# Expert weights read once: ScalarE rounds each loaded piece into the high copy

**Profiler page.** The page is one execution under the profiler, slowest core; times in us unless marked ns, Lnnn a source line. Parts: engine busy times, 40 slices in busy tenths (PEclk is TensorE's granted clock), DMA queues, the critical chain, the costliest instruction groups (busy, mean ns, idle before and its releaser), DMA issues.

```text
span 400.2 us, 8025 instructions
## 1 busy us (share of the span) xinstructions
PE 350.3 (88%) x2174; PEld 262.5 (66%) x2195; DVE 221.0 (55%) x589; ACT 147.9 (37%) x296; POOL 199.4 (50%) x284
## 2 busy tenths in 40 slices
PE   3799999999997987968899669999999999999940
PEld 3588889888886876844566446666666666666630
DVE  1876776767779777544768404444444444444420
ACT  1135455454444443222533214333433344334410
POOL 7836658568474678862177732333333333333330
PEclk9999999999998898557999959999999999999995
DMA  6915577583856465452257433333333333333226
GB/s 192 369 29 158 151 242 222 164 248 94 260 165 188 159 187 160 158 160 67 40 123 185 122 66 51 59 53 56 55 62 54 53 53 53 53 53 53 40 29 220
DMA packets 38819, 49.06 MB, mean 123 GB/s; under 512 B 4614, under 2 KB 29549, under 8 KB 38765
## 3 DMA queue, kind: packets, MB, share of 16 engines
q0 software_dynamic: 15728, 21.96, 25.6%
q1 hardware_dynamic: 22709, 26.75, 22.0%
q10 hardware_dynamic: 360, 0.08, 0.1%
HBM read 35.98 MB, written 14.90 MB: 127 GB/s over the span
## 4 chain that ended last, share of the span: by engine, by line
PE 53%; DMA 14%; POOL 12%; issue 7%; DVE 7%; SPq 3%; ACT 1%; POOLq 0%; DVEq 0%; ACTq 0%
PE score_banks L943 8%; PE score_banks L949 7%; PE score_banks L945 7%; POOL sorted_rows L487 7%; DMA wh_sb<-in_L_ffn_W_dram 4%; PE bank L943 4%; PE bank L945 4%; PE bank L949 4%; PE bank L918 3%; PE bank L968 3%; DMA accumulator<-probsT,ids 3%; PE score_banks L836 3%; PE bank L932 2%; DMA w_piece<-in_L_ffn_W_dram 2%; PE bank L801 2%
## 5 line engine op out<-in xcount | busy, mean ns | idle before, releaser
L496 POOL DMA_INDIRECT accumulator<-probsT,ids x39 | 61.0, 1565 | 123.2 <-ACT probsT L742 116.1
L1319 DVE TENSOR_TENSOR small_area<-bank,hTh 128x512 bf16<-128x512 f32 x39 | 27.0, 691 | 83.8 <-ACT hTh L733 83.8
L943 PE MATMUL score_banks<-wh_sb,xTh 128*128 x156 | 57.1, 448 | 1.3 <-DVE small_area L1307 1.2
L707 ACT COPY probsT<-bank 128x512 f32<-128x512 f32 (+1 forms) x50 | 28.7, 575 | 67.8 <-PE bank L901 51.7
L949 PE MATMUL score_banks<-wh_sb,small_area 128*128 x156 | 48.9, 394 | 0.0
L945 PE MATMUL score_banks<-low_area,xTh 128*128 x136 | 43.6, 390 | 1.6 <-issue 0.2
L918 PEld LDWEIGHTS bank<-vblock,probsT 128*128 128x128 f32 x320 | 43.5, 203 | 1.9 <-issue 0.3
L918 PE MATMUL bank<-vblock,probsT 128*128 128x34 f32 (+1 forms) x320 | 43.2, 278 | 0.1
L487 POOL DMA_INDIRECT sorted_rows<-rows,slot x32 | 33.1, 1035 | 12.9 <-issue 8.4
L742 ACT ACTIVATE probsT<-bank,weight 128x256 f32<-128x256 f32 x39 | 18.5, 475 | 53.9 <-DMA accumulator<-probsT,ids 21.2
L730 ACT ACTIVATE wqo_sb<-score_banks 128x512 f32<-128x512 f32 x39 | 23.4, 599 | 31.9 <-PE score_banks L949 31.8
(11 more groups left out here) (170 smaller groups left out, 653.0 us busy)
## 6 DMA issues: line engine op xcount, KB each, us to landing
w_piece<-in_L_ffn_W_dram SPq DMA_DIRECT2D x48, 256.0 KB, 3.8
wh_sb<-in_L_ffn_W_dram POOLq DMA_DIRECT2D x24, 512.0 KB, 5.7
probs<-sorted_rows SPq DMA_DIRECT2D x39, 130.0 KB, 2.1
accumulator<-rows SPq DMA_DIRECT2D x16, 128.0 KB, 1.9
rows<-in_x_dram SPq DMA_DIRECT2D x2, 896.0 KB, 8.0
sorted_rows<-w_piece SPq DMA_DIRECT2D x9, 130.0 KB
accumulator<-probsT,ids POOLq DMA_INDIRECT x39, 3.8
sorted_rows<-rows,slot POOLq DMA_INDIRECT x32, 3.6
```

What stands on the lines that cost most here:

```text
L496: pool.indirect_dma_start(out=acc, out_offset=bass.IndirectOffsetOnAxis(ap=ids[:, j:j + 1].bitcast(U32), axis=0), in_=y_sb[j % 2], in_offs ...
L707: act.copy(probsT[:, c0:c1, :].rearrange("p k n -> p (k n)"), bank_p[(3 * other + g) % 2][:, (c0 - 4 * g) * P:(c1 - 4 * g) * P]).then_inc( ...
L943: pe.matmul(psum, high[:, k, :], wh_sb[:, bass.ds(e, 1), c, n:n + width], start=k == 0, stop=False)
L1319: dve.tensor_tensor(hTl.rearrange("p k n -> p (k n)"), hT_psum, hTh.rearrange("p k n -> p (k n)").bitcast(F32), ALU.subtract).then_inc(hTl ...
```

**Old kernel.**

| what | value |
|---|---|
| three runs, median (lowest to highest) | 408.88 us (401.01 to 411.77) |
| the profiled execution, its span | 401.95 us, 400.2 us |
| PE / DVE / ACT / POOL busy | 350.3 / 221.0 / 147.9 / 199.4 us |
| DMA read from HBM | 35.98 MB |
| casting loads into wh_sb | 24 of 512 KB, median 5.7 us to landing |
| piece loads | 48 of 256 KB, median 3.8 us to landing |

**Reference program.**

```
x = x + tanh(g_xattn) * cross_attention(layernorm(x), ctx)       # 2 x 1024 x 256, 16 heads, 77 keys
n = layernorm(x)
top_vals, top_idx = top_k(n @ Wg, 2)                             # 8 experts, softmax of the two
for e in range(8):
    u = n @ W1[e]; v = n @ W2[e]                                 # 256 x 512
    y = (u * sigmoid(u) * v) @ W3[e]                             # 512 x 256
    out += y * weights[..., e]
x = x + tanh(g_ffn) * out
```

**Modification.** GpSimd's casting loads go, with their semaphore. ScalarE copies each piece, once it has landed, from `w_piece` to `wh_sb`, which rounds it; the subtractions wait for that copy in place of the two loads. In ScalarE's order pieces 1 and 2 of a step are copied behind the probsT copies of groups 1 and 2, and piece 0 of the next step behind the exponential.

```diff
-        w_high_loaded = sem("w_high_loaded")
+        w_high_ready = [sem(f"w_high_ready{k}") for k in range(3)]
...
-            def load_high(e):
-
-                if e >= 1:
-                    pool.wait_ge(w_high_loaded, 16 * 3 * e)
-                for w, at in ((w1[e], 0), (w2[e], 2), (w3[e], 4)):
-                    pool.dma_start(wh_sb[:, e, at:at + 2, :].rearrange("p c n -> p (c n)").rearrange(
-                        "p (k n) -> p k n", n=w.shape[1]), w.rearrange("(k p) n -> p k n", p=P)).then_inc(w_high_loaded, 16)
-
             def split_low(t):
...
-                pool.wait_ge(w_high_loaded, 16 * 3 * (e + 1))
-                pool.wait_ge(w_piece_loaded[2], (t - SPLIT[0] + 1) * 16)
+                pool.wait_ge(w_high_ready[2], t - SPLIT[0] + 1)
...
-            load_high(0)
...
-                        if t % 2 == 1 and (t + 1) // 2 < E:
-                            load_high((t + 1) // 2)
...
+            def round_weights(t, index, parity, k):
+                act.wait_ge(w_piece_loaded[k], (t - SPLIT[0] + 1) * 16)
+                act.copy(wh_sb[:, bass.ds(index, 1), 3 * parity + k, :], w_piece[:, k, :].unsqueeze(1)).then_inc(w_high_ready[k], 1)
+
             def attention_step(t, parity, pair):
...
+                    if g >= 1 and middle(t, *SPLIT):
+                        round_weights(t, pair - 1, parity, g)
                 if middle(t, 0, TT - 1):
                     bias_q(t + 1)
                 if middle(t, 0, TT):
                     act.wait_ge(shifted_ready, t + 1)
                     act.activation(shifted, shifted, ACT.Exp, scale=SQ).then_inc(probs_ready, 1)
+                if middle(t, SPLIT[0] - 1, SPLIT[1] - 1):
+                    round_weights(t + 1, pair - 1 + parity, other, 0)
...
             def split_low(t, parity, pair, k):
 
-                if k == 0:
-                    dve.wait_ge(w_high_loaded, pair * 16 * 3)
-                dve.wait_ge(w_piece_loaded[k], (t - SPLIT[0] + 1) * 16)
+                dve.wait_ge(w_high_ready[k], t - SPLIT[0] + 1)
```

**Predicted.** TensorE, fed by DVE and ScalarE, bounds the attention steps; a reload loop makes them 9.8 us against 8.7, about 15 us over 14 steps. Added to 401 to 412 us, less a little, this gives 420 us (405 to 431).

**After the run.** The kernel now needs 3.0% more time.

The changed kernel takes 414.25 us (median of four runs, 410.75 to 414.79) against 405.46 us for the kernel before in the same comparison (401.01 to 411.77): a ratio of 1.030, 95% interval 1.023 to 1.037, slower. The executions of one kernel differ by several us, so the steps are compared inside the traces. The two profiled spans are 400.2 and 412.7 us.

A forecast was written before the change was run, and what follows sets the result against it.

The forecast's parts named there:

- a slack DMA became part of the loop from step to step: Attention steps: piece 0's reload, free only after DVE's subtraction, joins the loop through ScalarE's rounding; 9.8 us a step against 8.7.
- The length of the loop: Attention step, x1 to next x1, through load issue, landing, rounding and first probsT copy: 9.8 us against 8.7.
- The term that missed: Attention steps: the longer loop costs about 15 us over the 14 steps in which it acts.
- loop term: Attention steps: 9.8 us a step against 8.7, about 15 us over 14 steps.
- The base: Whole kernel before the change: 401 to 412 us, to which the loop's 15 us less a little were added.
- a little: Whole kernel: unsized deduction from the added 15 us, for quieter DMA queues.
- ScalarE has room for the roundings: Attention steps: ScalarE idles 1.8 us a step; copies take about 0.59 us each, the two besides piece 0 mostly fit.
- The other side: Attention steps: without casting loads, stretched steps fall to 8.3 us, gaining about 8 us; kernel 400 us; chance of faster 0.12.
- The GpSimd issue: GpSimd in the attention steps: removing 24 casting loads saves 17 us of issue, not the bound in most steps.

**Why the prediction was right in direction, and where its terms missed.**

- **Main cause, as forecast: a slack DMA became part of the loop from step to step.** The prediction was that ScalarE's rounding of piece 0, placed ahead of its first probsT copy (the transposed probabilities, on which TensorE waits), would wait for a load that can only start after the previous step's subtraction. After the change the eight regular attention steps, from the 2nd to the 10th store of x1 (the attended rows that close a step), take 9.52 us each instead of 8.68, and ScalarE waits about 4 us in each for that piece. With that rounding alone moved behind the second probsT copy the steps take 8.31 us and the kernel 399.05 us instead of 414.25; with ScalarE's order kept, but the buffer freed and reloaded earlier, they take 8.31 us and the kernel 398.98 us. Either cut of the loop ends the loss.
- **The length of the loop.** Forecast: 1.46 us from x1 to the issue of the load, 2.7 for the load, 0.59 for the rounding, 0.59 for the probsT copy, 4.42 to the next x1, together 9.8 us. The step from 52.30 to 61.65 us takes 9.35 and eight steps average 9.52. Of the 0.4 us by which this step is shorter, 0.2 are an earlier issue (1.23 us behind x1); the rest is spread over the other terms (2.66, 0.52, 0.58 and 4.36 us).
- **The term that missed: about 1.1 us in each of 14 steps, 15 us.** The 14 steps in which the subtraction of piece 0 stands behind x1 run from the 1st to the 15th store of x1. They took 131.19 us before and 142.12 after: 10.9 us more, not 15, and unevenly. The first lost 3.2, the next eight 0.84 each (6.7 together), the last five 1.0 together. The first is 1.8 us longer than the second (11.12 against 9.35), with TensorE's products slowed by the lower clock; this was not forecast. Four of the last five already took 10.3 to 13.8 us before the change, longer than the forecast loop, with DVE's routing and GpSimd's scatters in their chain, which may be why the loop added so little there. That was not tried.
- **What luck did.** Another 2.0 us, not forecast either, were lost ahead of the first store to a later start and a lower clock, before any rounding ran. With the 1.8 us of the first step, 3.8 of the 12.5 us between the profiled spans come from terms that the forecast did not have, while its loop term was too large. So part of the closeness of 414.25 us to the forecast 420 is errors that cancel. Whether the wait itself, in which TensorE idled 1.36 us, brought the clock down in the first step is not shown.
- **The base.** The forecast took 401 to 412 us for the kernel before, without naming one value in it, and added 15 us less a little. Its 420 us are 11 us above 408.88, the median of the three runs then known, and 14.5 above 405.46, that of the four runs of the comparison. The measured change is 8.8 us between the medians and 12.5 between the profiled spans.
- **ScalarE has room for the roundings: right in the regular steps.** Each took 0.63 us, and 48 copies of that size that wait for no load, added to the kernel before, left the steps at 8.65 us. That kernel as a whole took 410.52 against 405.66 us, with most of the difference between the profiled spans (6.6 of 7.8 us) at a low clock ahead of its first store. The Trainium skill, "VectorE: DVE Perf Modes", section "The TRN2 errata", has for a ScalarE operation between SBUF tensors 224 cycles at 1.2 GHz plus one for each element where no faster mode applies; an estimate by that is 0.61 us for 512 elements, and the trace agrees.
- **The other side had the steps right and the sizes wrong.** It was named as the way to a faster kernel that without the casting loads the pieces land in about 2 us and the stretched steps fall from 9.1 to 8.3 us, about 8 us in all. With the casting loads gone and the rounding moved out of the loop the steps do take 8.31 instead of 8.68 us. But the pieces land in 3.2 us (median), the eight steps gain 3.0 us, and the kernel takes 399.05 us against 405.66 for the kernel before in that comparison, a ratio of 0.985 (0.972 to 0.998); the profiled spans are 398.3 and 400.2 us. In the change as made this gain is covered by a loop cost of 1.2 us a step (9.52 less 8.31). The GpSimd issue that went with the casting loads was put at 17 us; it sums to 18.4 in the trace.

**What to carry to other kernels.**

Before a consumer is put into an engine's program order, look at when its buffer is freed and reloaded: from the freeing instruction through issue, landing and the new consumer to whatever stands behind it on that engine. If this path leads back to the freeing instruction, the DMA's latency is paid in every step, even when the engine is 41% busy and DMA traffic falls. The Trainium skill, "DMA: Bandwidth & Descriptors", section "Rules for kernel authors", says to issue a DMA early and wait on its semaphore late; here moving the wait behind ScalarE's next four copies, or the subtraction that frees the buffer ahead of x1 together with the issue ahead of one store, was worth 15 us.

**What was not expected of the hardware.**

TensorE's granted clock in the first 40 us differs between executions of nearly the same start. From 26 to 32 us it was 1.00 in the kernel before and 0.50 in the kernel with 48 added ScalarE copies (and in the one whose buffer was freed earlier, whose first store came at 46.52 us). In the six microseconds ahead of these TensorE was busy for 5.54 us in all three. With the buffer freed earlier the first six score products in this stretch took 3.43 us against 1.80 in the kernel before, as at the lower level of 1.2 GHz; its row of the granted clock, in tenths for each fortieth of the span, shows the dip in the third and fourth place (20 to 40 us):

```profile
PEclk9867999999999998556999969999999999999995
```

That is 6 to 7 us of a 400 us kernel, as much as the change itself cost in its regular steps. The first added copy ran at 39.05 us, behind the dip. What decides it was not tried.
